# Attention with an adjacency mask: the first step's maxima taken from q and k themselves, other queues and another order while inputs load

## The diff under test

- The first step's maxima read q_hi, q_lo, k_hi and k_lo where they lie, on the 32 partitions of their head, as three matmuls that accumulate for each 512 columns. Later steps read the stacks as before.
- The first graph's key stacks are filled by GpSimd's DMA queue in place of ScalarE's.
- All eight blocks of the first step's adjacency are loaded at once; four of them into the buffer of the probabilities, which is empty then.
- k is made before q; their weights are loaded by ScalarE's queue. The masks by columns are made after the maxima in the list. The next graph's x is requested right after v is copied.
- TensorE multiplies nine tiles of zeros before the first inputs are there.

```diff
+    WARM = 9
+    FILLS = 5
...
-    BEFORE = ([("adj",), ("weights",), ("adj_cols",), ("q",), ("mask", 1, 0), ("copy", "q"), ("k",), ("mask", 1, 1),
-               ("copy", "k"), ("low", "q"), ("low", "k"), ("mask", 1, 2), ("mask", 1, 3)]
+    BEFORE = ([("adj",), ("k",), ("q",), ("copy", "k"), ("copy", "q"), ("mask", 1, 0), ("low", "k"), ("low", "q"),
+               ("weights",)]
+              + [("mask", 1, c) for c in range(1, NB)] + [("max", 1, c, h) for h in range(H) for c in range(NB)]
               + [("mask_cols", 1, i) for i in range(PAIRS)]
-              + [("max", 1, c, h) for h in range(H) for c in range(NB)]
-              + [("mask", 2, 0), ("shift",), ("shift_row",), ("max", 2, 0, 0), ("max", 2, 0, 1), ("v",), ("copy", "v")]
+              + [("shift",), ("shift_row",), ("mask", 2, 0), ("max", 2, 0, 0), ("v",), ("copy", "v"), ("max", 2, 0, 1)]
...
+        early = probs[:].bitcast(I32).rearrange("p r (a h) n -> p r a (h n)", a=2)
+        early_cols = early[:, 1].rearrange("p a (k q) -> p a k q", k=2)
...
+        def stacks_full(eng, b, h):
+
+            if b == 0:
+                eng.wait_ge(first_k_loaded[h], 16 * STACK_DMAS // 2)
+            eng.wait_ge(stacks_loaded[h], 16 * (STACK_DMAS * b + STACK_DMAS // 2))
...
-                    eng.dma_start(dst, src).then_inc(stacks_loaded[h], 16)
...
+                    eng.dma_start(dst, src).then_inc(first_k_loaded[h] if eng is nc.gpsimd else stacks_loaded[h], 16)
...
-                if item == ("scores", 0) and s % 2 == 0 and s < STEPS - 2:
-
-                    sp.wait_ge(v_ready, s // 2 + 1)
-                    sp.wait_ge(hi_ready, 2 * (s // 2 + 1))
-                    sp.dma_start(x_t[:], x_cols[s // 2 + 1]).then_inc(x_loaded, 16)
+                if item == ("copy", "v"):
+
+                    b = graph_of(s)
+                    if b + 1 < B:
+                        sp.wait_ge(v_ready, b + 1)
+                        sp.wait_ge(hi_ready, 2 * (b + 1))
+                        sp.dma_start(x_t[:], x_cols[b + 1]).then_inc(x_loaded, 16)
...
-                    for c in range(2):
-                        sp.dma_start(adj_in[:, c, :], adj_blocks[c]).then_inc(adj_loaded[c], 16)
+
+                    for c in range(NB):
+                        sp.dma_start(adj_in[:, c, :] if c < 2 else early[:, 0, c - 2, :], adj_blocks[c]
+                                     ).then_inc(adj_loaded[c] if c < 2 else early_loaded[c - 2], 16)
+                    for i in range(PAIRS):
+                        sp.dma_start(adj_cols_in[:, i] if i < 2 else early_cols[:, i - 2], adj_pairs[0, 0, i]
+                                     ).then_inc(adj_cols_loaded[i] if i < 2 else early_loaded[i], 16)
...
+                if item == ("low", "k") and s == -1:
+                    fill_stack(pool, s, "k")
...
+            pe.wait_ge(fills, 1)
+            for i in range(WARM):
+                nc.tensor.matmul(scores[i % 2][:], warm[:, 0:P], warm[:], start=True, stop=True)
...
+                    natural = to == 0
+                    if natural:
+                        pe.wait_ge(lo_ready, 2)
+                    elif c == 0 and (to % 2 == 0 or to == 1):
+                        stacks_full(pe, to // 2, h)
                     q_t, k_t = q_stack[(to // 2) % 2], k_stack[(to // 2) % 2]
-                    for i in range(2):
+                    for i in range(2 if natural else 0):
+                        for k, (q_part, k_part) in enumerate(((q_hi, k_hi), (q_hi, k_lo), (q_lo, k_hi))):
+                            last = nc.tensor.matmul(job[slot][:, i * HALF:i * HALF + HALF],
+                                                    q_part[DK * h:DK * h + DK, c * P:c * P + P],
+                                                    k_part[DK * h:DK * h + DK, i * HALF:i * HALF + HALF],
+                                                    start=(k == 0), stop=(k == 2))
...
+            act.dma_start(wk_sb[:], wk).then_inc(qk_weights_loaded, 16)
+            act.dma_start(wq_sb[:], wq).then_inc(qk_weights_loaded, 16)
...
-                if item == ("low", "k") and s == -1:
-                    fill_stack(act, s, "k")
...
+            nc.vector.memset(warm[:], 0.0).then_inc(fills, 1)
```

More of the change, by code:

```diff
@@ L53, in build_kernel @@
     STACK_DMAS = 3 * 2
-    FILLS = 4
+    WARM = 9
+    FILLS = 5
     ADDS = (SUMMED - 1) * (MT // SUMMED)
@@ L145, in build_kernel @@
         ones = sb("ones", [P, DK], F32)
+        warm = sb("warm", [P, HALF], BF16)
         wq_sb = sb("wq_sb", [P, P], F32)
@@ L199, in build_kernel @@
         adj_loaded = [sem(f"adj_loaded{i}") for i in range(2)]
+        early_loaded = [sem(f"early_loaded{i}") for i in range(4)]
         adj_cols_loaded = [sem(f"adj_cols_loaded{i}") for i in range(2)]
         stacks_loaded = [sem(f"stacks_loaded{h}") for h in range(H)]
+        first_k_loaded = [sem(f"first_k_loaded{h}") for h in range(H)]
         shift_loaded = sem("shift_loaded")
@@ L243, in fill_stack @@
             hi, lo = (q_hi, q_lo) if which == "q" else (k_hi, k_lo)
-            eng.wait_ge(lo_ready, 2 * b + (1 if which == "q" else 2))
+            eng.wait_ge(lo_ready, 2 * b + (1 if which == "q" and b else 2))
             if b >= 2:
@@ L275, in _ @@
             sp.dma_start(x_t[:], x_cols[0]).then_inc(x_loaded, 16)
-            sp.dma_start(wq_sb[:], wq).then_inc(qk_weights_loaded, 16)
-            sp.dma_start(wk_sb[:], wk).then_inc(qk_weights_loaded, 16)
             def part(s, item, n):
-                if item == ("scores", 0) and s % 2 == 0 and s < STEPS - 2:
-                    sp.wait_ge(v_ready, s // 2 + 1)
-                    sp.wait_ge(hi_ready, 2 * (s // 2 + 1))
-                    sp.dma_start(x_t[:], x_cols[s // 2 + 1]).then_inc(x_loaded, 16)
+                if item == ("copy", "v"):
[4 more added lines that the diff above has]
+                        sp.dma_start(x_t[:], x_cols[b + 1]).then_inc(x_loaded, 16)
                 if item[0] == "low" and (item[1] == "q" or s >= 0):
@@ L291, in part @@
                 if item[0] == "adj":
-                    for c in range(2):
-                        sp.dma_start(adj_in[:, c, :], adj_blocks[c]).then_inc(adj_loaded[c], 16)
+                    for c in range(NB):
[4 more added lines that the diff above has]
+                                     ).then_inc(adj_cols_loaded[i] if i < 2 else early_loaded[i], 16)
                 if item[0] == "mask":
                     to, c = s + item[1], item[2]
-                    if to + (c + 2) // NB < STEPS:
+                    if to + (c + 2) // NB < STEPS and (to > 0 or c >= 2):
                         sp.wait_ge(masks_made, NB * to + c + 1)
                         sp.dma_start(adj_in[:, c % 2, :], adj_blocks[NB * to + c + 2]).then_inc(adj_loaded[c % 2], 16)
-                if item[0] == "adj_cols":
-                    for i in range(2):
-                        sp.dma_start(adj_cols_in[:, i], adj_pairs[0, 0, i]).then_inc(adj_cols_loaded[i], 16)
                 if item[0] == "mask_cols":
@@ L305, in part @@
                     to = made + (item[2] + 2) // PAIRS
-                    if to < STEPS:
+                    if to < STEPS and (made > 0 or item[2] >= 2):
                         sp.wait_ge(mask_cols_made, PAIRS * made + item[2] + 1)
@@ L373, in part @@
                         pe.wait_ge(consts, 4)
+                        if s == 0:
+                            for k in range(H):
+                                stacks_full(pe, 0, k)
                         pe.wait_ge(shift_loaded, 16 * (s + 1))
@@ L402, in part @@
                     to = s + item[1]
-                    if c == 0 and to % 2 == 0:
-                        pe.wait_ge(stacks_loaded[h], 16 * STACK_DMAS * (to // 2 + 1))
-                    q_t, k_t = q_stack[(to // 2) % 2], k_stack[(to // 2) % 2]
-                    for i in range(2):
+                    natural = to == 0
[3 more added lines that the diff above has]
+                        stacks_full(pe, to // 2, h)
+                    q_t, k_t = q_stack[(to // 2) % 2], k_stack[(to // 2) % 2]
+                    for i in range(2 if natural else 0):
[4 more added lines that the diff above has]
+                                                    start=(k == 0), stop=(k == 2))
+                    for i in range(0 if natural else 2):
                         last = nc.tensor.matmul(job[slot][:, i * HALF:i * HALF + HALF],
@@ L461, in part @@
                         act.wait_ge(scores_ready, s * TILES + t + 1)
+                    if s == 0 and t == 0:
+                        act.wait_ge(masks_made, NB)
+                        act.wait_ge(mask_cols_made, PAIRS)
                     if t % H == 0 and s * MT + t // H >= RING:
@@ L484, in part @@
                     else:
-                        for h in range(H):
-                            act.wait_ge(stacks_loaded[h], 16 * STACK_DMAS * b)
+                        for h in range(H if b else 0):
+                            stacks_full(act, b - 1, h)
```

(23 more changed lines are left out.)

## What the kernel has to compute

```python
Q, K, V = (einsum('bnd,hde->bhne', x, W) for W in (Wq, Wk, Wv))   # x (8, 1024, 128), 4 heads of 32
scores = einsum('bhne,bhme->bhnm', Q, K) / sqrt(32)
attn = softmax(where(adj[:, None] > 0, scores, -inf), axis=-1)     # adj (8, 1024, 1024), int32
heads = einsum('bhnm,bhme->bhne', attn, V)
out = layernorm(x + concat(heads) @ Wo.T + bo)
```

## Baseline

| What | Value |
|---|---|
| Median of 3 runs | 623.42 us (621.2 to 625.21) |
| Profiled execution, its own time | 623.58 us |
| Its span in the trace | 621.6 us |
| Busy over the span | PE 93%, VectorE 78%, ScalarE 75%, GpSimd 75% |
| Granted TensorE clock, 10 to 15 us | 1.00 |
| Granted clock, 15 to 16 us, and in each stretch from 20 to 55 us | 0.64, then 0.50 |
| Granted clock, 60 to 100 us | 1.00 |
| VectorE, hi/lo subtractions | 9.90 to 11.13 us and 11.78 to 13.01 us |
| Store and reload of the maxima | 1.4 us and 2.1 us to landing |

### One profiled run, no edit

The page is one execution under the profiler, slowest core; times in us unless marked ns, Lnnn a source line. Parts: engine busy times, 40 slices in busy tenths (PEclk is TensorE's granted clock), DMA queues, the critical chain, the costliest instruction groups (busy, mean ns, idle before and its releaser), DMA issues.

```text
span 621.6 us, 9476 instructions
## 1 busy us (share of the span) xinstructions
PE 579.0 (93%) x3016; PEld 279.7 (45%) x3016; DVE 484.7 (78%) x893; ACT 468.6 (75%) x761; POOL 463.1 (75%) x161
## 2 busy tenths in 40 slices
PE   3499999999999999999999999999999999999893
PEld 1235544544454544544454554544454544544331
DVE  1396778878798888878798788878798878886573
ACT  3225778887888779887888889887888879887652
POOL 4000788969799788969799698969798788999421
PEclk9556999999999999999999999999999999999998
DMA  8954875469627785469637785469627785421011
GB/s 270 229 196 138 229 196 169 142 183 251 191 88 240 196 223 173 137 189 247 198 101 227 208 227 172 140 193 245 204 89 236 190 231 175 122 84 36 1 35 34
DMA packets 61313, 106.20 MB, mean 171 GB/s; under 512 B 9424, under 2 KB 26448, under 8 KB 61264
## 3 DMA queue, kind: packets, MB, share of 16 engines
q1 hardware_dynamic: 60688, 104.03, 57.9%
q10 hardware_dynamic: 576, 1.57, 1.2%
HBM read 75.96 MB, written 4.46 MB: 129 GB/s over the span
## 4 chain that ended last, share of the span: by engine, by line
PE 66%; SPq 9%; DMA 6%; issue 3%; POOL 3%; DVE 3%; ACT 2%; DVEq 0%; ACTq 0%; POOLq 0%
PE job L407 15%; PE heads_acc L392 15%; PE scores L383 14%; PE scores L382 11%; SPq L256 8%; DMA k_stack<-k_lo 6%; PE job L433 4%; POOL prob_sums L270 3%; PE job L413 2%; PE job L441 2%; PE job L420 1%; DVE q_lo L563 1%; ACT q_hi L487 1%; ACT probs L466 1%; ACT y_norm L519 0%
## 5 line engine op out<-in xcount | busy, mean ns | idle before, releaser
L466 ACT ACTIVATE probs<-scores 128x512 f32<-128x512 f32 x512 | 285.9, 599 | 95.4 <-DVE scores L539 54.5
L548 DVE CUSTOM_DVE_ANT_0 masked_scores<-job,mask 128x1024 bf16<-128x1024 f32 x256 | 307.4, 1221 | 45.0 <-PE job L407 40.8
L270 POOL TENSOR_TENSOR prob_sums<-prob_sums,probs 128x2048 f32<-128x2048 f32 x60 | 275.6, 4593 | 32.7 <-ACT probs L466 27.3
L383 PE MATMUL scores<-q_stack,k_stack 97*128 97x512 f32 x512 | 255.8, 549 | 1.3 <-ACT probs L466 1.3
L270 POOL TENSOR_TENSOR prob_sums<-probs 128x2048 f32<-128x2048 f32 x30 | 137.4, 4579 | 90.1 <-ACT probs L466 59.2
L407 PE MATMUL job<-k_stack,q_stack 96*128 96x512 f32 x512 | 178.7, 434 | 21.0 <-DMA k_stack<-k_lo 16.1
L382 PE MATMUL scores<-mask_cols,minus_ident 128*128 128x512 bf16 x384 | 150.5, 392 | 2.4 <-ACT probs L466 2.3
L407 PEld LDWEIGHTS job<-k_stack,q_stack 96*128 96x128 f32 x512 | 95.2, 200 | 84.2 <-issue 48.1
L392 PE MATMUL heads_acc<-probs,values 128*32 128x512 f32 x1024 | 125.0, 598 | 0.0
L383 PEld LDWEIGHTS scores<-q_stack,k_stack 97*128 97x128 f32 x512 | 102.0, 199 | 10.0 <-ACT probs L466 3.7
L539 DVE TENSOR_TENSOR scores<-scores,mask_cols 128x512 f32<-128x512 f32 x128 | 88.1, 695 | 15.8 <-PE scores L383 14.2
(11 more groups left out here) (41 smaller groups left out, 265.9 us busy)
## 6 DMA issues: line engine op xcount, KB each, us to landing
adj_in<-adj SPq DMA_DIRECT2D x64, 512.0 KB, 4.5
adj_cols_in<-adj_cols SPq DMA_DIRECT2D x64, 512.0 KB, 4.4
q_stack<-q_hi SPq DMA_DIRECT2D x64, 128.0 KB, 2.5
k_stack<-k_hi SPq DMA_DIRECT2D x56, 128.0 KB, 5.3
x_t<-x_cols SPq DMA_DIRECT2D x8, 512.0 KB, 6.1
q_stack<-q_lo SPq DMA_DIRECT2D x32, 128.0 KB, 2.5
x_res<-x SPq DMA_DIRECT2D x16, 256.0 KB, 5.7
out<-y_norm SPq DMA_DIRECT2D x16, 256.0 KB, 2.3
```

The lines of the kernel that those rows point to most:

```text
L270: ops.tensor_tensor(prob_sums[:, i].rearrange("p h n -> p (h n)"), before.rearrange("p h n -> p (h n)"), probs[:, g % RING].rearrange("p h ...
L383: nc.tensor.matmul(bank[:], k_stack[par][:, h, mt * P:mt * P + P], q_stack[par][:, half, h, :], start=t in BY_VECTOR, stop=True).then_inc( ...
L466: nc.scalar.activation(probs[:, (t // H) % RING, t % H, :], scores[(s * TILES + t) % 3][:], ACT.Exp, scale=SCALE).then_inc(probs_ready, 1)
L548: nc.vector.tensor_tensor_reduce(out=masked_scores[:, slot, :], in0=job[slot][:], in1=mask[:, c, :], scale=1.0, scalar=LOWEST, op0=ALU.sub ...
```

## Timing with the edit

The kernel now needs 3.0% more time.

The median went from 623.62 us to 641.55 us (638.69 to 644.83 in 4 runs): a ratio of 1.030, 95% interval 1.0271 to 1.033, so 18 us slower. The profiled execution took 643.44 us, with a span of 641.6 us against 621.6 us.

What follows compares the result with a forecast made beforehand. TensorE was to set the prologue's pace at full clock: 16 jobs from 11.3 us plus 22.5 us end at 34 us, reduction at 35 us, then 5.5 us; first score tile near 41 us, 12 us sooner, giving 611.5 us, range 608 to 627 us.

Steps and rivals of the forecast that it cites:

- From there to the end little changes: From the first score tile (53.16 us before) to the end: little changes, so what the prologue loses comes off the time.
- The clock was to hold: First maxima: full clock expected to hold, with only 2.3 us idle between q and the maxima and no gaps.
- the 1.4 us of the sum: First maxima: six matmuls for a job take 1.4 us, a little over the reduction's 1.22 us.
- The way to a slower kernel that the prediction named: First maxima: 32-row matmuls do not keep the clock up; 2.8 us a job, 634 us; slower by over 1%: 0.17.
- The chance of 0.17 for slower: Whole kernel: chance given to slower by over 1%, against 0.70 for faster by over 1% and 0.13 for within 1%.
- a condition that no row bore on: First maxima: all the prologue's times hold only at the full clock; at half clock 16 jobs take 45 us.
- The sum under its condition: Prologue at full clock: remainders near 11.3 us, last reduction at 35 us, first score tile near 41 us, 12 us sooner.
- the 5.5 us in the sum: Between last reduction and first score tile: store, reload and v job should take 5.5 us, against 7.7 us at half clock.
- The stacks were in time: Prologue loads: the stacks' 3 MB, now behind 4 MB of adjacency, should be in by 33 us.
- The zeros: Ahead of q and k: zeros should let both run at the faster rate (1.88 us against 3.45 us), done near 9 us.

## Afterwards

### Why the prediction was wrong

**The main cause.** The change is slower by 18 us for two reasons, both measured. The next graph's x, requested right after v is copied, stands ahead of the k stack's copies: undoing this alone brought 641.55 us to 627.75 us (13.8 us), and doing it alone took the kernel before from 622.44 us to 634.03 us (11.6 us). And the first maxima on 32 partitions run at half clock: with the same number of matmuls on 128 partitions the kernel (x requested as before) took 615.34 us in place of 627.75 us, and with the maxima read from the stacks again 617.95 us. So the move of x costs 11.6 to 13.8 us, the 32-partition maxima in place of the stacks cost 9.8 us, and the rest of the change gains 4.5 us. These differences come from one chain of runs, so that they add up to 641.5 us is no further proof; the 11.6 us, measured in the other kernel, are one for the move.

**"From there to the end little changes": wrong, and the dearest step.** The prediction looked only at the prologue and gave the moved request of x no term at all. The move comes once for each later graph. It puts 512 KB on DMA engines that are already full, between the requests of the q stack and of the k stack. TensorE's wait for the k stack grew from 0.35 us to 1.53 us at the second graph and was 0.34 us with x put back. At the first it grew from 0.49 us to 3.17 us, but 2.15 us of this were left with x put back. These go with a pair of the q stack's requests that took SyncE 2.95 us in place of 1.24 us there, and why it did stays open. After four such waits, of 1.5 to 3.2 us, the granted clock went to 0.50, for some 20 us together, which by the two rates is about 10 us of work (an estimate). The waits themselves add about 7 us (11.6 us in all; before, 4.8 us without the first stack's 11.3 us); a part of these 17 us was hidden, as only 13.9 us were lost behind the prologue. The Trainium skill, "DMA: Bandwidth & Descriptors", section "Two DMAs through the same engine are not ordered", says that within one queue of an engine descriptors start in order. TensorE's start on the k stack 1.7 us later, after a request that came no later, agrees with that. The 512 KB take 1.8 us at the 286 GB/s that the engines moved then, by an estimate.

**The clock was to hold, with only 2.3 us idle ahead of the maxima and no gaps within them: wrong.** The idle time was 2.45 us and the maxima left no gaps, and the clock fell to half at about 16.7 us and stayed there until after the last of them. A job took 2.56 us in place of the 1.4 us of the sum, and the maxima ended at 52.65 us in place of 35 us. The fall itself did not need the 32 rows. With x put back it came at 11.0 us, still in the idle time, and with the maxima on 128 partitions at 12.5 us, 0.2 us after they began. The rows made a difference to the return: 32-partition matmuls without a gap did not bring the clock back in 34 and 38 us, and 128-partition matmuls did some 3 us after they began. The Trainium skill, "TensorE: Matmul & The Clock Gate", section "Part 1: The HAM clock gate", says that the throttled state is the default and that activity releases it. The trace with 128 partitions agrees. In the one with 32, TensorE stayed at 1.2 GHz with a busy share of 1.00.

**The way to a slower kernel that the prediction named: near in mechanism, too dear, and only a part.** It said that 32-row matmuls might not keep the clock up, with 2.8 us a job, the first score tile near 64 us and 634 us in all. Measured: 2.56 us a job, and with x requested as before a first score tile at 57.62 us and a time of 627.75 us (59.24 us and 641.55 us with the whole change). The rest of the loss came from the moved x, which it did not name. The chance of 0.17 for slower was too low for a condition that no row bore on: the trace before had no stretch of 32-partition matmuls.

**The sum under its condition: close.** Where the clock held, a job took 1.49 us (17.9 us for 12), the last reduction ended at 38.98 us and the first score tile started at 43.84 us, against 1.4, 35 and 41 us. That kernel, with the maxima on 128 partitions, took 615.3 us where 611.5 us was predicted. The first score tile was 2.8 us late, as the remainders were ready at 12.1 us, not 11.3 us, and the first jobs still ran at half clock. The way from the last reduction to it took 4.9 us, against the 5.5 us in the sum. Behind it the first graph's wait of 1.56 us and half clock from 73.9 to 80.7 us took more: of the 9.3 us that the first score tile was ahead of the kernel before, 5.9 us were left at the first step's multiply of the heads, and 7.1 us at the end. The stacks were in time: TensorE read them at 37.55 us without a wait.

**The zeros: right in part.** k and q both ran at the fast rate (1.98 and 1.88 us) in the three kernels where k began 0.2 to 1.2 us after the zeros. In the profiled run of the change the inputs came later, k began 1.78 us after the zeros, at 6.98 us, and took 3.39 us, as q had before (3.45 us). The granted clock reads 1.00 in all these stretches, so before its first fall the rate has to be read from the jobs themselves.

### What to carry to other kernels

A diff named for its prologue can move a load in the steady state: look for every request that changes its place, and ask what stands behind it when the DMA engines are full, even if the request itself takes 0.4 us. Price an array that is short of rows at both clocks, because a busy share of 1.00 did not guarantee the full clock. In this case three 32-row matmuls in place of one of 96 rows cost 9.8 us at half clock. Their stand-in on 128 rows, mostly at the full clock, saved 2.6 us (615.34 us against 617.95 us); no run had the 32-row ones at the full clock throughout. A wait of 1.5 us can cost the work behind it as well, by the clock that falls.

### What the runs showed of the hardware

- 34 us of back-to-back 32-partition matmuls of 512 columns at half clock (0.43 us each) did not bring the clock back, nor did 38 us of them with x requested as before; 128-partition matmuls did in about 3 us. The 96-partition pairs that VectorE paced, one pair every 1.27 us, did not either, from 19.7 to 41 us. As they leave TensorE idle in between, they do not tell what rows alone do.
- At the full clock a 512-column matmul follows the last by 0.23 us on 32 partitions as on 128 (14.85 to 15.08 us, 15.98 to 16.21 us). The Trainium skill, "TensorE: Matmul & The Clock Gate", section "Why this matters for your kernels", says that a single matmul of 32 rows takes as long as one of 128; these rows agree.
- Products of zeros on all partitions had the effect of work: 0.2 to 1.2 us after nine of them the next job took 1.98 us, where the first job of the kernel before took 3.45 us.
- TensorE's waits for the k stack of 1.53, 1.61, 1.73 and 3.17 us (the change), of 1.70, 1.71, 1.82 and 2.28 us (the kernel before with x moved) and of 1.56 us (maxima on 128 partitions) were followed by a fall of the clock; those of 2.15 us (x put back), 1.42 us (x moved in the kernel before) and 1.37 us (the change) were not. So the length of a wait alone does not tell whether the clock falls, and what else decides it stays open.
